# Building an expert-sorted table of tokens: indirect stores to the slots instead of computed indices and indirect gathers

**Trace summary.** One profiled execution on the slowest core, in us unless ns is written; L12 is line 12 of the kernel. 1 busy time (PEld: TensorE's weight loads), 2 busy tenths in 40 slices (PEclk: granted clock), 3 DMA queues, 4 the chain that ended last, 5 costly groups with the idle time before them and its releaser, 6 DMA issues.

```text
span 252.6 us, 6201 instructions
## 1 busy us (share of the span) xinstructions
PE 210.3 (83%) x2039; PEld 171.0 (68%) x2039; DVE 153.3 (61%) x487; ACT 137.4 (54%) x419; POOL 119.8 (47%) x245
## 2 busy tenths in 40 slices
PE   0869999999999999999658998115999999999810
PEld 0727776777777777777435585115999999999810
DVE  4366777777776768777507456852555565556404
ACT  2328798888787898888712323202544544454300
POOL 1850944353545344533443514067267776764320
PEclk9999999999999999999995999655999999999995
DMA  6583606060503200000000000612012211121025
GB/s 205 204 300 89 198 3 208 3 210 0 193 18 107 107 0 4 3 0 0 5 0 3 0 0 0 154 18 53 21 36 51 44 44 46 45 41 42 2 64 187
DMA packets 10448, 17.10 MB, mean 68 GB/s; under 512 B 1839, under 2 KB 6067, under 8 KB 10418
## 3 DMA queue, kind: packets, MB, share of 16 engines
q1 hardware_dynamic: 8946, 14.13, 17.7%
q0 software_dynamic: 1472, 2.59, 4.7%
HBM read 14.07 MB, written 3.10 MB: 68 GB/s over the span
## 4 chain that ended last, share of the span: by engine, by line
PE 76%; DVE 9%; DMA 6%; POOL 3%; issue 3%; ACT 1%; SPq 1%; POOLq 0%; ACTq 0%; DVEq 0%
PE bank L784 17%; PE bank L650 10%; PE bank L640 10%; PE bank L794 8%; PE bank L623 8%; PE bank L671 7%; PE bank L625 5%; DMA ctx_sb<-ctx_keys 2%; PE bank L600 2%; PE bank L716 1%; DMA planes_sb<-planes 1%; POOL row_in_tile L464 1%; DMA slot_sb<-table,slot_row 1%; DVE neg_max L881 1%; PE bank L773 1%
## 5 line engine op out<-in xcount | busy, mean ns | idle before, releaser
L519 ACT ACTIVATE p_sb<-bank,neg_max 128x257 f32<-128x257 f32 x128 | 59.1, 474 | 22.8 <-DVE neg_max L881 15.6
L881 DVE TENSOR_REDUCE neg_max<-bank 128x1 f32<-128x257 f32 x128 | 45.4, 416 | 8.6 <-PE bank L640 8.6
L784 PE MATMUL bank<-slot_ft,w_now 128*128 128x128 f32 x368 | 48.9, 281 | 0.5 <-ACT slot_ft L567 0.4
L784 PEld LDWEIGHTS bank<-slot_ft,w_now 128*128 128x128 f32 x368 | 46.1, 197 | 1.0 <-ACT slot_ft L567 0.7
L401 POOL TENSOR_TENSOR o_half<-o_masked 128x64 f32<-128x64 f32 x32 | 10.2, 320 | 55.8 <-DVE o_masked L900 55.8
L528 ACT ACTIVATE pt_sb<-bank 128x512 f32<-128x512 f32 x64 | 35.0, 612 | 0.3 <-PE bank L650 0.3
L650 PE MATMUL bank<-ident,p_sb 128*128 128x128 f32 x256 | 33.3, 273 | 2.0 <-ACT pt_sb L528 2.0
L476 POOL DMA_INDIRECT planes<-y_sb,y_row x23 | 23.1, 1006 | 20.7 <-DVE slot_meta L1032 12.2
L650 PEld LDWEIGHTS bank<-ident,p_sb 128*128 128x128 f32 x256 | 28.9, 141 | 2.5 <-ACT p_sb L519 2.2
L640 PE MATMUL bank<-kv_sb,qbd_sb 32*128 32x257 f32 x256 | 27.2, 427 | 2.6 <-DVE kv_sb L889 2.5
L1068 DVE TENSOR_TENSOR hid_ft<-silu_sb,bank 128x512 f32<-128x512 f32 x23 | 15.8, 687 | 20.3 <-PE bank L784 18.9
(11 more groups left out here) (148 smaller groups left out, 302.9 us busy)
## 6 DMA issues: line engine op xcount, KB each, us to landing
ctx_sb<-ctx_keys SPq DMA_DIRECT2D x8, 512.0 KB, 4.1
w_sb<-w SPq DMA_DIRECT2D x8, 512.0 KB, 5.0
wo_sb<-wo SPq DMA_DIRECT2D x8, 256.0 KB, 5.2
table<-rows_tok SPq DMA_DIRECT2D x2, 520.0 KB
planes_sb<-planes SPq DMA_DIRECT2D x4, 256.0 KB, 3.7
x_tok<-x SPq DMA_DIRECT2D x2, 256.0 KB, 3.1
out<-planes_sb SPq DMA_DIRECT2D x2, 256.0 KB, 2.3
w_sb<-weights SPq DMA_DIRECT2D x1, 384.0 KB, 4.2
```

The source lines that it names most:

```text
L519: act.activation(p_sb[b % 2][:, g, :], s_bank[g][:, 0:SKV], ACT.Exp, bias=neg_max[b % 2][:, g:g + 1], accum_out=sum_last[:, 0, b, g:g + 1] ...
L784: last = pe.matmul(bank[2 * m + s % 2][:, tile(c)], w01_now[s % 2][:, m, tile(c)], slot_ft[s % 2][:], start=True, stop=True)
L881: dve.tensor_reduce(neg_max[b % 2][:, g:g + 1], s_bank[g][:, 0:SKV], AX.X, ALU.max, negate=True).then_inc(max_ready, 1)
```

**Old kernel.**

| | us |
|---|---|
| runs of the kernel | 255.09, 257.46, 258.17 |
| median | 257.46 |
| profiled execution's own time | 254.45 |
| its span | 252.6 |

**Task.**

```python
gate_logits = inputs @ gate_kernel                     # 1024 tokens x 8 experts
weights, selected_experts = top_k(gate_logits, 2)
weights = softmax(weights)
sorted_hidden = take(repeat(inputs_2d, 2), argsort(ravel(selected_experts)))   # 2048 rows, by expert
layer_3 = (silu(sorted_hidden @ w0[e]) * (sorted_hidden @ w1[e])) @ wo[e]      # e: the row's expert
out = sum over the token's two rows of weight * layer_3, in the tokens' order
x = x + out
```

**Patch.** Each row is stored directly to its slot's place in the table, by 16 indirect stores of 128 rows (one for each choice and each tile of tokens). The table now has a row for every slot, 23 x 128, and is filled with empty rows by one plain transfer issued after the last of the experts' weights. The one-hot matrices, the products on TensorE and `slot_row` are left out. The tiles of slots are loaded by plain transfers from the sync engine's queue, after all 16 stores have landed, six ahead as before.

```diff
-TABLE_ROWS = TOPK * TOK
+TABLE_ROWS = SLOT_TILES * 128
@@ sync engine
-            sp.dma_start(table[TABLE_ROWS:TABLE_ROWS + 1, :], empty_row[0:1, :]).then_inc(table_stored, 16)
...
-            for c in range(TOPK):
-                if c == 1:
-                    sp.wait_ge(twin_ready, 2)
-                sp.wait_ge(top_w_ready, c + 1)
-                sp.dma_start(table[TOK * c:TOK * (c + 1), :].rearrange("(t p) r -> p t r", p=128),
-                             rows_tok[:, :, c, :]).then_inc(table_stored, 16)
+            sp.dma_start(table.rearrange("(s p) r -> p s r", p=128),
+                         empty_row[:].unsqueeze(1).to_broadcast([128, SLOT_TILES, ROW])).then_inc(table_cleared, 16)
+
+            sp.wait_ge(rows_stored, 16 * TOPK * NT)
+            for s in range(SLOT_TILES):
+                if s >= SLOT_BUFS:
+
+                    sp.wait_ge(slot_turned, s - SLOT_BUFS + 1)
+                    sp.wait_ge(meta_kept, s - SLOT_BUFS + 1)
+                sp.dma_start(slot_sb[s % SLOT_BUFS][:], table[tile(s), :]).then_inc(slot_in[s % SLOT_BUFS], 16)
@@ GpSimd
-            pool.wait_ge(in_tile_ready, 1)
-            ne = [128, TOPK, NT, SLOT_TILES]
-            for part in range(2):
-                pool.tensor_tensor(row_in_tile[:, part, :, :].rearrange("p (c t) s -> p c t s", c=TOPK), in_tile[:],
-                                   row_back[:, part, :, :].unsqueeze(3).to_broadcast(ne), ALU.mult
-                                   ).then_inc(row_in_tile_ready, 1)
-
-            pool.wait_ge(table_stored, 16 * (TOPK + 1))
-            pool.wait_ge(slot_row_ready, 1)
-            for s in range(SLOT_BUFS):
-                gather(s)
+            pool.wait_ge(table_cleared, 16)
+            pool.wait_ge(slot_at_ready, 1)
+            pool.wait_ge(top_w_ready, TOPK)
+            pool.wait_ge(twin_ready, 2)
+            for c in range(TOPK):
+                for t in range(NT):
+                    pool.indirect_dma_start(table, bass.IndirectOffsetOnAxis(slot_at[:, c, t:t + 1], 0),
+                                            rows_tok[:, t, c, :], None).then_inc(rows_stored, 16)
...
-                if s + SLOT_BUFS < SLOT_TILES:
-
-                    pool.wait_ge(slot_turned, s + 1)
-                    pool.wait_ge(meta_kept, s + 1)
-                    gather(s + SLOT_BUFS)
@@ TensorE
-            pe.wait_ge(row_in_tile_ready, 2)
-            for n in range(TOPK * NT):
-                if n % NT == 0:
-                    pe.wait_ge(at_slot_ready, n // NT + 1)
-                for part in range(2):
-                    last = pe.matmul(bank[5][:, 0:SLOT_TILES], at_slot[:, n, :], row_in_tile[:, part, n, :],
-                                     start=(n == 0 and part == 0), stop=(n == TOPK * NT - 1 and part == 1))
-            last.then_inc(slot_row_done, 1)
@@ VectorE
-            own(dve.tensor_copy(slot_at[:], slot_of[:]))
-            dve.tensor_scalar(slot_tile[:], slot_at[:], 7, None, ALU.logical_shift_right)
-            own(dve.tensor_scalar(slot_in_tile[:], slot_at[:], 127, None, ALU.bitwise_and))
-
-            ne = [128, TOPK, NT, SLOT_TILES]
-            dve.tensor_tensor(in_tile[:], slot_tile[:].unsqueeze(3).to_broadcast(ne),
-                              tile_no[:].unsqueeze(1).unsqueeze(1).to_broadcast(ne), ALU.is_equal).then_inc(in_tile_ready, 1)
-            for c in range(TOPK):
-                shape = [128, NT, 128]
-                dve.tensor_tensor(at_slot[:, NT * c:NT * (c + 1), :], slot_in_tile[:, c, :].unsqueeze(2).to_broadcast(shape),
-                                  slot_nos[:].unsqueeze(1).to_broadcast(shape), ALU.is_equal).then_inc(at_slot_ready, 1)
-
-            dve.wait_ge(slot_row_done, 1)
-            dve.tensor_scalar(slot_row[:], bank[5][:, 0:SLOT_TILES], -1.0, float(TABLE_ROWS), ALU.mult, ALU.add
-                              ).then_inc(slot_row_ready, 1)
+            dve.tensor_copy(slot_at[:], slot_of[:]).then_inc(slot_at_ready, 1)
```

More of the change, by code:

```diff
@@ L140, in build @@
         slot_at = sb("slot_at", [128, TOPK, NT], U32)
[L141 to L149, removed]
         tile_after = sb("tile_after", [1, SLOT_TILES, E])
@@ L167, in build @@
         planes = nc.dram_tensor("planes", (TOPK * TOK, D), F32).ap()
-        table = nc.dram_tensor("table", (TABLE_ROWS + 1, ROW), F32).ap()
+        table = nc.dram_tensor("table", (TABLE_ROWS, ROW), F32).ap()
         bank = [stack.enter_context(nc.psum_tensor(f"bank{n}", [128, 512], F32)) for n in range(8)]
@@ L181, in build @@
         ctx_in = [sem(f"ctx_in{n}") for n in range(CTX_BUFS)]
-        expert_in, table_stored = sem("expert_in"), sem("table_stored")
+        expert_in, table_cleared, rows_stored = sem("expert_in"), sem("table_cleared"), sem("rows_stored")
         slot_in = [sem(f"slot_in{n}") for n in range(SLOT_BUFS)]
@@ L221, in build @@
             sem(n) for n in ("empty_ready", "twin_ready", "tile_expert_ready", "x2_ready"))
-        in_tile_ready, row_in_tile_ready, at_slot_ready, slot_row_done, slot_row_ready = (
-            sem(n) for n in ("in_tile_ready", "row_in_tile_ready", "at_slot_ready", "slot_row_done", "slot_row_ready"))
+        slot_at_ready = sem("slot_at_ready")
         block = stack.enter_context(nc.Block())
@@ L347, in _ @@
             pool.iota(tile_no[:], [[1, SLOT_TILES]], base=0, channel_multiplier=0,
[L348 to L353, removed]
                       allow_small_or_imprecise_dtypes=True).then_inc(consts_ready, 1)
@@ L745, in _ @@
             pe.wait_ge(chosen_ready, 1)
-            pe.wait_ge(consts_ready, 10)
+            pe.wait_ge(consts_ready, 8)
             for t in range(NT):
@@ L979, in _ @@
             own(last)
-            dve.wait_ge(consts_ready, 10)
+            dve.wait_ge(consts_ready, 8)
             te = [128, NT, E]
```

**Forecast.** Bound by one chain, no engine full, from finished slot numbers to the first slot tile; its end moves from 172.93 to 189.4 us, so 257.5 + 16.5 = 274 us, range 269 to 279.

**Effect.** Change in run time: +6.0%.

| | before | changed |
|---|---|---|
| median of the runs, us | 255.49 | 270.78 |
| lowest to highest, us | 253.97 to 258.36 | 269.55 to 272.44 |
| runs | 10 | 10 |
| span of the profiled execution, us | 252.6 | 271.3 |

The changed kernel is slower: ratio 1.0604, 95% interval 1.0554 to 1.0654, or 15.3 us between the medians.

What follows compares the result with a forecast made beforehand.

Steps and rivals of the forecast that it cites:

- the new chain: From `slot_at` to the first slot tile: 16 indirect stores, landing, plain load; ends at 189.4, 16.5 us later than before.
- the old chain: Before the change, from `slot_at` (162.98 us) to the first slot tile in its buffer (172.93): 9.95 us, no engine full.
- The last store's landing: After the sixteenth store's start at 182.6: 3.97 us until landed, taken from a store of the loop, giving 186.6.
- The plain load of a slot tile: After all stores have landed: 2.8 us for 65 KB, set against 3.59 plus about 0.4 for 256 KB, giving 189.4.
- The 15 intervals: Between the 16 stores on GpSimd: 1.25 us each, the gathers' pace, from 163.8 to 182.6.
- The clock: At the first products: low before and low again after a longer pause, so its price is already in the time.
- The gathers taken out of the loop: In the loop over 23 tiles: little given back, since TensorE sets its pace and did not wait for them.
- The way in which it might have ended not slower: Stores issued one per 0.25 us: chain 11.5 us against 9.95, time 259; within 2% given 0.03.

**Why the prediction was right.**

**The main cause.** The change puts 16 indirect stores one behind the other on the path between the routing and the experts' first product. GpSimd started one every 1.26 us, so the sixteenth started 19.2 us after the first; in that time TensorE was busy for 0.00 us and the DMA engines for 15%. With 8 stores (the second choices' rows left out) the kernel took 260.96 us, with all 16 it took 270.78, and with each row stored as two halves, in 32 stores, 289.96. With 16 stores of 64 rows, which move what the 8 move, it took 269.44. So the number of instructions sets the time, and rows and bytes hardly do. The prediction had this mechanism: all stores in a row at the pace of the gathers, then a landing, then a load.

**What the change gave back** was seen rightly too. The prediction let the new chain replace the old one whole. The one-hot matrices and what hangs on them were 5.7 us of the old chain, from `slot_at` to `slot_row`; putting them back ahead of the stores took the kernel to 275.51 us, 4.7 more. From the finished slot numbers to the first tile of slots in its buffer the old chain took 9.95 us and the new one 24.2. The difference is 14.3 of the measured 15.3 us; the forecast was 16.5.

**Where the size was off.** Three terms of the new chain missed, two of them by being too long:

- The last store's landing was put at 3.97 us from its start. It took 2.29, and this is the largest miss. The row for it had been misread: the last store of the kernel before starts at 241.63, not at 239.78, where the one before it starts, as GpSimd's timeline of that kernel shows:

```profile
239.78 0.98 POOL L476 DMA_INDIRECT planes<-y_sb,y_row  x1 [1.70 <-DVE y_sb L1051]
241.63 0.98 POOL L476 DMA_INDIRECT planes<-y_sb,y_row  x1 [0.87 <-DVE y_sb L1051]
```

  The chain runs through both stores. Read rightly it gives 2.12 us (241.63 to 243.75).
- The plain load of a slot tile was put at 2.8 us by a load of four times the bytes. It took 1.82.
- The 15 intervals were put at 18.75 us and took 19.2. The first store takes 1.24 us against 0.96 for the others, which is 0.3 of it; the gathers of the kernel before showed the same, as their first two starts are 1.53 us apart (169.59 and 171.12).

Together the new chain was forecast 2.2 us too long (26.4 for 24.2). The predicted time of 274 us also started from a median of 257.5, the median of three runs, while ten runs gave 255.49. These two make 4.2 us too much; the 1.0 us by which the medians differ more than the chain was in no term, and leaves the 3.2 us to 270.78. That this lies inside the range of 269 to 279 rests on the row of stores, whose size was nearly right.

**The clock** was said to cost no more than before, since it was low at the first products and would be low again after a longer pause. That holds. TensorE was granted 1.2 GHz in the pause of both kernels and 2.4 GHz from a few us after the first slot tile on (before: 0.50 of it from 163 to 173 us, all of it from 177.5 to 240; changed: 0.50 from 163.5 to 189.65 us, all of it from 197 to 250). The Trainium skill, page "TensorE: Matmul & The Clock Gate", Part 1, says that the throttled clock is the default and activity releases it, and these rows agree. In the profiled pair the clock came back 0.75 us later with the change, but the rows give no ground to put that down to the change: the kernel before with only the clearing added needed 6.9 us, and the changed kernel with the one-hot matrices put back 5.9. The measure is the time from the first slot tile's landing to the fourth group of eight products; the pause is how long TensorE had been idle at the first product.

| kernel | pause, us | landing to fourth group, us |
|---|---|---|
| before | 4.5 | 5.9 |
| before, with the clearing of the table added | 4.6 | 6.9 |
| changed, 8 stores | 16.1 | 6.8 |
| changed, one-hot matrices put back | 24.6 | 5.9 |
| changed, 16 stores of 64 rows | 25.1 | 5.9 |
| changed | 26.2 | 6.6 |
| changed, 32 stores of half the width | 46.3 | 6.8 |

The length of the pause doesn't order the last column, and it takes both values with the change and without it. What puts an execution at 5.9 or near 6.8 isn't shown.

**The gathers taken out of the loop** brought nothing, as forecast. From the landing of the first slot tile to the start of the last store the loop took 68.7 us before (172.93 to 241.63) and 69.5 after (189.65 to 259.11); the difference is that of the first products. Eight products took 0.89 us in both.

**The way in which it might have ended not slower** was that stores which wait for nothing would be issued faster than gathers, at 0.25 us each. The stores were issued at the gathers' pace, 1.26 us against 1.25. The latency of a single store is another number: 2.29 us from start to landing. The Trainium skill, "DMA: Bandwidth & Descriptors", section "Anatomy of one DMA", gives a fit of about 2.0 us plus the bytes over 436e3 for one transfer issued by GpSimd; an estimate by it for the 66,560 bytes of a store is 2.15 us. The measured 2.29 us are near it. Since the next store starts after 1.26 us, the latencies overlap, and one of them was paid here; the pace was paid 15 times.

**What stays open.** The medians differ by 1.0 us more than the chain explains. Worked out in the same way, against the kernel before as it was measured beside them, the remainder is 1.7 us with 8 stores, 1.2 with 16 stores of 64 rows, 0.5 with 32 stores and 0.0 with the one-hot matrices put back, and the clearing added alone to the kernel before took 256.34 beside 255.1 us (interval -0.2% to 0.8%). So about 1 us may be a price of the clearing, which all of these kernels have, but no run tells it from the spread. From the landing of the last store to the end the kernel before took 8.9 us in its one profile, and the six kernels that clear the table took 9.3 to 10.1; whether that is the clearing's doing isn't shown either. The slot numbers came 2.45 us later in the changed kernel's profile. About half of that is a low clock in the last products of attention (eight took 1.58 us instead of 1.06), which the kernel before with the clearing had too and the other four kernels with the clearing had not; the rest had arisen before and wasn't traced. Stores that start before all slot numbers are known weren't tried, nor were loads that wait for fewer stores.

**What to carry to other kernels.**

Count the instructions of an indirect transfer on the path before the bytes: here each cost GpSimd 1.26 us, one behind the other, and 1.20 us with half the rows. Indirect gathers that were spread through a loop under TensorE's work cost nothing that showed when they went, and the same kind of transfer gathered in one place ahead of that work cost 19.2 us for 16 of them. When the chain that ended last is read for the duration of one instruction, look up that instruction's own start in its engine's timeline; two instructions can stand in it end to end.

**What the runs showed of the hardware.**

- An indirect store's price hardly depends on its rows or bytes: starts were 1.26 us apart for 128 rows of 520 bytes, 1.26 for 128 rows of 260 bytes, and 1.20 for 64 rows of 520 bytes, by an estimate from the first and the last of these about 1 ns a row over a fixed part of some 1.14 us (1.20 - 0.06).
- The first of a row of indirect stores took 1.24 us and the others 0.96 (1.17 and 0.90 with 64 rows). The gathers of the kernel before had the same (1.23 and 0.94 to 0.98).
- After the last store had landed the sync engine started the first six plain loads of slot tiles 0.37 to 0.48 us apart (187.83, 188.20, 188.68, 189.15, 189.62, 190.10), each of the same 65 KB as a store, and the first landed after 1.82 us. GpSimd's stores were 1.26 us apart, about three times as far. The Trainium skill, "DMA: Bandwidth & Descriptors", section "SWDGE vs HWDGE vs iDMA", says that GpSimd computes descriptors in software and that the hardware path of the sync engine has the faster setup. The two paces agree with it.
- TensorE's clock came back at different points in executions of the same work. From the first slot tile's landing to the fourth group of eight products it took 5.9 us in three profiles and 6.6 to 6.9 in four, with idle times of TensorE before it from 4.5 to 46.3 us in no order.
